# Attention heads in groups of 8 by 4 batches instead of 16, expert units 8 heads sooner, expert-weight rests by adding DMAs

**Profile.** The page is one execution under the profiler, slowest core; times in us unless marked ns, Lnnn a source line. Parts: engine busy times, 40 slices in busy tenths (PEclk is TensorE's granted clock), DMA queues, the critical chain, the costliest instruction groups (busy, mean ns, idle before and its releaser), DMA issues.

```text
span 224.6 us, 2881 instructions
## 1 busy us (share of the span) xinstructions
PE 201.6 (90%) x844; PEld 143.9 (64%) x844; DVE 158.0 (70%) x309; ACT 91.5 (41%) x216; POOL 153.9 (69%) x185
## 2 busy tenths in 40 slices
PE   6788996794798899978999999989999899999994
PEld 6644662361475677745786776757876588788882
DVE  2757999989969784793868684796757837453334
ACT  3583695001932268036532222333531335744320
POOL 2197999999918699908819899929541555646860
PEclk9999999999999999999999999999999999999999
DMA  6899100200000004000000000000000000000001
GB/s 171 326 398 371 73 0 6 93 0 1 0 3 0 0 0 117 23 0 3 25 0 0 23 3 26 23 0 0 26 0 23 1 26 23 23 0 23 26 23 47
DMA packets 7166, 10.83 MB, mean 48 GB/s; under 512 B 1168, under 2 KB 5488, under 8 KB 7152
## 3 DMA queue, kind: packets, MB, share of 16 engines
q1 hardware_dynamic: 7152, 10.66, 14.0%
HBM read 8.56 MB, written 2.10 MB: 47 GB/s over the span
## 4 chain that ended last, share of the span: by engine, by line
PE 56%; DVE 18%; POOL 10%; issue 9%; ACT 4%; DMA 2%; DVEq 0%; SPq 0%; POOLq 0%; ACTq 0%
PE Y L660 13%; PE M L679 8%; PE M L681 8%; PE M L680 8%; PE Y L661 6%; POOL kv L291 5%; DVE mixT L798 5%; PE T L642 3%; POOL w_sb L377 3%; DVE z_sb L789 2%; PE R L704 2%; PE Y L679 2%; PE Y L680 2%; PE Y L681 2%; DVE stats L811 2%
## 5 line engine op out<-in xcount | busy, mean ns | idle before, releaser
L291 POOL TENSOR_TENSOR kv<-vT,cT 128x512 f32<-128x512 f32 x63 | 67.7, 1096 | 18.4 <-ACT vT L500 18.3
L660 PE MATMUL Y<-kv,toep 128*128 128x512 f32 x128 | 66.3, 599 | 10.0 <-DVE z_sb L789 4.9
L425 POOL TENSOR_TENSOR we_f<-we_f,ge 128x256 f32<-128x256 f32 x60 | 44.0, 734 | 33.8 <-issue 15.3
L789 DVE TENSOR_TENSOR z_sb<-Y,cT 128x512 f32<-128x512 f32 x64 | 42.9, 684 | 23.4 <-PE Y L661 23.4
L679 PE MATMUL M<-we_hi,xnT_hi 128*128 128x512 f32 x98 | 43.2, 441 | 3.9 <-DVE we_f L876 2.3
L661 PEld LDWEIGHTS Y<-kv,toep 128*128 128x128 f32 x128 | 24.2, 189 | 30.7 <-issue 30.7
L798 DVE TENSOR_REDUCE mixT<-z_sb 128x256 f32<-128x2304 f32 x16 | 40.7, 2544 | 1.1 <-PE T L642 0.8
L681 PE MATMUL M<-we_hi,xnT_lo 128*128 128x512 f32 x98 | 38.5, 393 | 0.0
L680 PE MATMUL M<-we_lo,xnT_hi 128*128 128x512 f32 x98 | 38.4, 392 | 0.0
L661 PE MATMUL Y<-kv,toep 128*128 128x256 f32 x128 | 38.0, 379 | 0.0
L660 PEld LDWEIGHTS Y<-kv,toep 128*128 128x128 f32 x128 | 23.0, 189 | 17.3 <-POOL kv L291 8.5
(11 more groups left out here) (94 smaller groups left out, 264.0 us busy)
## 6 DMA issues: line engine op xcount, KB each, us to landing
cT<-in_ctxt SPq DMA_DIRECT2D x4, 512.0 KB, 4.4
toep<-in_toep SPq DMA_DIRECT2D x4, 512.0 KB, 7.1
we_f<-in_we SPq DMA_DIRECT2D x2, 1024.0 KB, 12.7
out<-we_f SPq DMA_DIRECT2D x16, 128.0 KB, 1.7
x_sb<-in_x SPq DMA_DIRECT2D x3, 512.0 KB, 8.6
x_sb<-in_x SPq DMA_DIRECT2D x2, 256.0 KB, 3.6
be_f<-in_be SPq DMA_DIRECT2D x12, 8.0 KB
bias_row<-in_bias SPq DMA_DIRECT2D x1, 64.0 KB, 5.2
```

Source lines behind the costliest of these rows:

```text
L291: return eng.tensor_tensor(kv[:, h % KVS], vi, cj, ALU.mult)
L425: pool.tensor_tensor(acc2[:, g % 2, b], acc2[:, g % 2, b], ge[:, n % GES], ALU.add).then_inc(sum_s, 1)
L660: pe.matmul(y, toep[:, h, 0:P], m, start=True, stop=False)
L789: dve.tensor_tensor(z_sb[:, q % 2, h % QH, :, :, 0:J], Y[(H * g + h) % Y_BANKS][:].rearrange("p n (j i) -> p n j i", i=J), ci.broadcast_to ...
```

**Starting point.**

- time, median of 3: 226.67 us (226.22 to 227.68)
- the profiled execution's own time: 226.6 us
- its span in the profile: 224.6 us
- busy PE, DVE, POOL, ACT: 201.6, 158.0, 153.9, 91.5 us
- granted TensorE clock: 1.000 over the span
- first convolution begins (chain of waits): 16.22 us
- chain that ended last, shares: PE 56%, DVE 18%, POOL 10%, issue 9%, ACT 4%

**Task.**

```python
def xattn(v, k, bias, x1, x2, num_heads):           # v = layernorm(x), x1 = x2 = ctx
    vr, x1r, x2r = (t.reshape(B, H, num_heads, L) for t in (v, x1, x2))   # H = 16, num_heads = 8
    kv = vr[:, :, :, None, :] * x2r[:, :, None, :, :]
    k_f = rfft(k, n=2 * L)
    y = irfft(rfft(kv, n=2 * L) * k_f[None, :, None, None, :], n=2 * L)[..., :L]
    y = y + kv * bias.reshape(H, num_heads)[None, :, :, None, None]
    return einsum('bhijl,bhil->bhjl', y, x1r).reshape(B, D, L)

def ffn(x, Wr, We, be):
    w, sel = top_k(einsum('bsd,de->bse', x, Wr), 2)
    gate = einsum('bsk,bske->bse', softmax(w), one_hot(sel, E))
    for e in range(E):
        out = out + gate[..., e:e + 1] * (einsum('bsd,df->bsf', x, We[e]) + be[e])

x = x + tanh(g_xattn[0]) * xattn(layernorm(x), k, fside_S2_0, ctx_2048, ctx_2048, 8)
x = x + tanh(g_ffn[0]) * ffn(layernorm(x), Wr, We, be)
```

**Change tried.**

- A group is now 8 heads of 4 batches, two tiles of 128 rows (4 batches by 32 channels each): 8 groups of 8 heads and 8 expert units. The transposes, layer norms, routers and gates work on half as much at a time, twice as often. x, the context and the output are laid out on the host for it.
- The units begin at slot 20 (8 + 12) and the last 20 run alone; there are 84 slots and not 92.
- we_lo: ScalarE writes minus the rounded weights (two experts at a time, beside we_hi), and two DMAs issued by GpSimd at its slots 12 and 16 add the float32 weights onto it, four experts each. The eight subtractions of VectorE and GpSimd are gone.
- The context stays in SBUF for all groups; loads are smaller and in another order (the expert weights in four parts). The first tiles, the Toeplitz matrices of the first heads and the warm-up (16 + 4 transposes for 24 + 8) are smaller.
- The two transpose banks T are taken in turn by whole stages; the two reductions of a group run at slots 4 and 8 after its start.

```diff
-HALF = 2
-BH = BG // HALF
-QUADS = 4
-QH = H // QUADS
-UNITS = BG * E // 2
+QH = 4
+QS = QH * J
+TILES = B * S // P
+NT = 2
+G = TILES // NT
+HG = NT * QH
+HEADS = G * HG
+PER_TILE = E // 2
+UNITS = NT * PER_TILE
 LAG = 12
-SLOTS = H + LAG + G * UNITS
+FIRST_UNIT = HG + LAG
+SLOTS = FIRST_UNIT + G * UNITS
-WARM_UP, WARM_MORE = 24, 8
+WARM_UP, WARM_MORE = 16, 4
-AT_V = (10, 1)
-AT_BIASED, AT_SKIP, AT_SKIP_SUM = (11, 1), (12, 1), (15, 1)
-AT_MIX, AT_RESIDUAL, AT_ROOT1, AT_NORM1 = (4, -1), (4, -1), (5, -1), (6, -1)
-AT_XN, AT_ROUND, AT_REST = (9, -1), (9, -1), (8, -1)
-AT_ROUTE, AT_TOP, AT_GATES, AT_GATES_T = (10, -1), (10, -1), (11, -1), (14, -1)
-AT_BIAS0, AT_START0, AT_BIAS1, AT_START1 = (15, -1), (15, -1), (1, -2), (1, -2)
-WE_ROUND, WE_REST, WE_ODD = 4, 12, 9
-REDUCE_LATER = 4
+AT_V, AT_BIASED, AT_SKIP, AT_SKIP_SUM = (-5, 5), (-4, 6), (0, 8), (-1, 8)
+AT_MIX, AT_RESIDUAL, AT_ROOT1, AT_NORM1 = (12,), ((12,), (13,)), (13,), (14,)
+AT_XN, AT_ROUND, AT_REST = (17,), (17,), (16,)
+AT_ROUTE, AT_TOP, AT_ROUND_GATES, AT_GATES_T, AT_BIAS = (18,), (18,), (20,), (22,), (23,)
+POOL_GATES, POOL_GATES_REST = (24,), (25,)
+AT_REDUCE, POOL_NINTH = ((4,), (8,)), ((5,), (9,))
+AT_TANH, AT_GAINS, WE_ROUND, WE_REST, OTHER_REST = 2, 4, 7, (12, 16), 17
...
 # sync: the loads
+            for k in range(2):
+                for n in range(LB):
+                    es_ = slice(E // 2 * k, E // 2 * (k + 1))
+                    sp.dma_start(we_f[:, n, es_], we[es_, P * n:P * (n + 1)].rearrange("e p f -> p e f")).then_inc(we_in[k][n], 16)
...
 # gpsimd
-                if slot in range(WE_REST, WE_REST + 2 * WCH, 2):
-
-                    n = (slot - WE_REST) // 2
-                    if n % 2 == 0:
-                        pool.wait_ge(we_hi_s, n + 1)
-                        pool.tensor_tensor(piece(we_lo, n), piece(we_f, n), piece(we_hi, n), ALU.subtract).then_inc(we_lo_s, 1)
+                if slot in WE_REST:
+
+                    k = WE_REST.index(slot)
+                    es_ = slice(E // 2 * k, E // 2 * (k + 1))
+                    pool.wait_ge(we_in[k][0], 16)
+                    pool.wait_ge(we_in[k][1], 16)
+                    pool.wait_ge(we_neg_s, WE_PARTS * (k + 1))
+                    pool.dma_start(we_lo[:, :, es_], we_f[:, :, es_], accum_op=ALU.add).then_inc(we_lo_s[k], 16)
...
 # scalar
-                if 0 <= slot - WE_ROUND < WCH:
-                    n = slot - WE_ROUND
-                    act.wait_ge(we_in[n // (WCH // LB)], 16)
-                    act.activation(piece(we_hi, n), piece(we_f, n), ACT.Copy).then_inc(we_hi_s, 1)
+                if 0 <= slot - WE_ROUND < LB * WE_PARTS:
+                    k, n = divmod(slot - WE_ROUND, LB)
+                    act.wait_ge(we_in[k // 2][n], 16)
+                    act.activation(experts(we_hi, n, k), experts(we_f, n, k), ACT.Copy).then_inc(we_hi_s, 1)
+                    act.activation(experts(we_lo, n, k), experts(we_f, n, k), ACT.Copy, scale=-1.0).then_inc(we_neg_s, 1)
...
 # tensor, unit
-                if g == 0 and u == 0:
-                    pe.wait_ge(we_lo_s, WCH // 2)
-                    pe.wait_ge(we_odd_s, WCH // 2)
+                if k < PER_TILE:
+                    pe.wait_ge(we_hi_s, LB * (q + 1))
+                    pe.wait_ge(we_lo_s[q // 2], 16)
...
 # vector
-                if slot in range(WE_ODD, WE_ODD + WCH, 2):
-                    n = slot - WE_ODD + 1
-                    dve.wait_ge(we_hi_s, n + 1)
-                    dve.tensor_tensor(piece(we_lo, n), piece(we_f, n), piece(we_hi, n), ALU.subtract).then_inc(we_odd_s, 1)
```

More of the change, by code:

```diff
@@ L77 @@
-WE_ROUND, WE_REST, WE_ODD = 4, 12, 9
-REDUCE_LATER = 4
[L81 to L89, removed]
+TAIL = HEADS - FIRST_UNIT + 1
+TAIL_BANKS = (1, 3, 4, 2, 0)
+WARM_UP, WARM_MORE = 16, 4
+WE_PARTS = E // 2
+AT_STATS, AT_ROOT, AT_SCALES, AT_NORM = ((-11, 0), (-10, 0)), (-10, 0), (-9, 2), (-9, 2)
@@ L92, in unit_at, with due, first_due @@
+def due(slot, at):
+    if len(at) > 1 and slot == at[1]:
+        return (1,)
+    g, h = divmod(slot - at[0], HG)
+    return (g,) if h == 0 and 0 <= g < G and (g > 1 or len(at) == 1) else ()
+def first_due(slot, at, first):
+    return due(slot, at) + ((0,) if slot == first else ())
 def unit_at(slot):
-    k = slot - H - LAG
+    k = slot - FIRST_UNIT
     return (divmod(k, UNITS),) if 0 <= k < G * UNITS else ()
 def unit_bank(k):
-    return k % UNIT_BANKS if k < TAIL else (k - TAIL) % (UNIT_BANKS + Y_BANKS)
+    return k % UNIT_BANKS if k < TAIL else TAIL_BANKS[(k - TAIL) % len(TAIL_BANKS)]
@@ L120, with scale_count, turn_of, turn_count @@
 V, MIX, XN = "v", "mix", "xn"
-TURNS = [(V, 0)]
+TURNS = [(V, 0, t) for t in range(NT)]
 for _slot in range(SLOTS):
     for _kind, _at in ((MIX, AT_MIX), (XN, AT_XN), (V, AT_V)):
[L124 to L134, removed]
+        TURNS += [(_kind, _g, 0) for _g in due(_slot, _at)]
+def scale_count(g, t):
+    return NT + g if g else t + 1
+def turn_of(kind, g, t):
+    return TURNS.index((kind, g, t if (kind, g) == (V, 0) else 0))
+def turn_count(kind, g, t=0):
+    return turn_of(kind, g, t) + 1
 def build(nc, x, bias, ctxt_in, g_xattn, g_ffn, toep_in, wr, we, be, out):
@@ L206, in build @@
[L206 to L211, removed]
+        mv = sb("mv", [P, TILES, 2])
+        sd = sb("sd", [P, TILES])
+        rstd = sb("rstd", [P, TILES])
+        shift = sb("shift", [P, TILES])
+        v_sb = sb("v_sb", [P, NT, L])
@@ new lines, in build @@
+        vbT = sb("vbT", [P, NT, LB, BG, QS])
+        w_sb = sb("w_sb", [P, NT * NB * QH, J])
+        u_sb = sb("u_sb", [P, 2, NT, NB, QH])
+        vT = sb("vT", [P, 2, NT, LB, BG, QS])
+        cT = sb("cT", [P, G, NT, LB, BG, QS])
+        kv = sb("kv", [P, KVS, NB, J, J])
+        z_sb = sb("z_sb", [P, 2, QH, NB, J, J + 1])
+        mixT = sb("mixT", [P, 2, NT, NB, QH, J])
+        x1 = sb("x1", [P, 2, NT, L])
+        stats1 = sb("stats1", [P, NT, 6])
+        mv1 = sb("mv1", [P, NT, 2])
@@ new lines, in build @@
+        sd1 = sb("sd1", [P, NT])
+        rstd1 = sb("rstd1", [P, NT])
+        shift1 = sb("shift1", [P, NT])
+        xn = sb("xn", [P, NT, L])
+        xnT_hi = sb("xnT_hi", [P, 2, NT, LB, P], F32R)
+        xnT_lo = sb("xnT_lo", [P, 2, NT, LB, P], F32R)
+        logits_hi = sb("logits_hi", [P, NT, E])
+        logits = sb("logits", [P, NT, E])
+        top8 = sb("top8", [P, NT, 8])
+        idx8 = sb("idx8", [P, NT, 8], U32)
+        diff = sb("diff", [P, NT])
+        tdiff = sb("tdiff", [P, NT])
@@ L212, in build @@
+        wts = sb("wts", [P, NT, TOP])
+        hit = sb("hit", [P, NT * TOP, E])
+        gk = sb("gk", [P, NT, TOP, E])
+        gate = sb("gate", [P, 2, NT, E])
+        gate_parts = sb("gate_parts", [P, PARTS, NT, E])
+        gate_r = sb("gate_r", [P, NT, E], F32R)
+        gateT = sb("gateT", [PARTS * NT * E, P], F32R)
+        acc, acc2 = we_f[:, 0], we_f[:, 1]
         ge = sb("ge", [P, GES, F])
-        Y = [bank(f"Y{n}", [P, LB * BG, PAIR]) for n in range(Y_BANKS)]
+        Y = [bank(f"Y{n}", [P, NB, PAIR]) for n in range(Y_BANKS)]
@@ L216, in build @@
         M = [bank(f"M{n}", [P, 2, F]) for n in range(UNIT_BANKS)]
[L217 to L222, removed]
+        T = [bank(f"T{n}", [P, NT * LB, P]) for n in range(2)]
+        R = bank("R", [P, NT * F])
+        x_tile_in = [sem(f"x_tile_loaded{t}") for t in range(NT)]
+        x_in = [sem(f"x_loaded{n}") for n in range(G // 2)]
@@ L223, in build @@
         cT_in = [sem(f"ctxT_loaded{g}") for g in range(G)]
-        toep_s = [sem(f"toep_loaded{q}") for q in range(QUADS)]
-        we_in, wr_in, g_in = [sem(f"we_loaded{n}") for n in range(LB)], sem("wr_loaded"), sem("gains_loaded")
+        toep_s = [sem(f"toep_loaded{n}") for n in range(5)]
+        we_in = [[sem(f"we_loaded{k}_{n}") for n in range(LB)] for k in range(2)]
+        wr_in, g_in, bias_in = sem("wr_loaded"), sem("gains_loaded"), sem("bias_loaded")
         ident0, ident_s = sem("ident_zeroed"), sem("ident_ready")
@@ L228, in build @@
         iota_s, eps_s, tanh_s, gains_s = sem("iota_ready"), sem("eps_ready"), sem("tanh_ready"), sem("gains_ready")
-        we_odd_s = sem("we_lo_odd_ready")
-        we_hi_s, we_lo_s = sem("we_hi_ready"), sem("we_lo_even_ready")
+        we_neg_s = sem("we_lo_begun")
+        we_hi_s, we_lo_s = sem("we_hi_ready"), [sem(f"we_lo_ready{k}") for k in range(2)]
         wr_hi_s, wr_lo_s = sem("wr_hi_ready"), sem("wr_lo_ready")
@@ L252, in build @@
         start_s, add_s = sem("bias_copied"), sem("unit_added")
-        acc_s, gated_s, sum_s, total_s = sem("acc_half_added"), sem("unit_gated"), sem("gated_summed"), sem("row_total_ready")
-        last_s = sem("last_row_begun")
+        acc_s, gated_s, sum_s, total_s = sem("acc_half_added"), sem("unit_gated"), sem("gated_summed"), sem("tile_total_ready")
+        last_s = sem("last_tile_begun")
         m_s = sem("unit_ready")
-        out_s = [[sem(f"out_stored{n}_{b}") for b in range(BG)] for n in range(2)]
```

(201 more changed lines are left out.)

472 lines of the change are left out of this document (202 added, 270 removed).

**Effect.** New time over old: 1.1375, so slower.

The change makes the kernel slower: 261.28 us median (257.15 to 261.59) against 227.18 us before, ratio 1.1375 with a 95% interval of 1.1255 to 1.1494. The ratio leaves out runs with an unusually low clock, which the median holds, so it corresponds to about 258 us. The profiled execution took 257.15 us, its span 255.3 us.

The account below looks back on a forecast made before the run. VectorE and GpSimd bound the kernel until the first expert unit, TensorE after it; a first unit 18.5 us sooner, less 9, 2.5 and 1 us, takes 6 us off 226.67: 220.5 us predicted, range 215.5 to 226.

Parts of the forecast that it names:

- About 1 us in waits: Behind the first unit: more, smaller stages may cost TensorE about 1 us in waits.
- The first unit at about 48 us: Head of the kernel: units start 8 heads sooner, so the first begins at about 48 us, 18.5 sooner than 66.69.
- the way to the other side: Before the first unit: slow or late adding DMAs hold units and heads some 10 us, about 230 us; slower by over 1% 0.08.
- 1.80 us a head: Before the first unit: 28 heads take 50.5 us from 16.22 us, and 20 heads are reckoned at the same rate.
- about one: Kernel start: smaller first loads and warm-up let the heads start about a microsecond sooner.
- The scaling: Before the first unit: 20 heads at the old 1.80 us each, with VectorE and GpSimd full there.
- The 3 us that leave VectorE: Before the first unit: the rests of the weights leave VectorE, making the first unit some 3 us sooner.
- What lies behind the first unit: From first unit to end: TensorE stays full; 8 more heads, half a group's transposes and routing, and waits are added.
- 9, 2.5 and 1 more: Behind the first unit, in us: about 9 for 8 heads, 2.5 for half a group's transposes and routing, 1 for waits.
- the forecast's gain of 6 us: Whole kernel: net 18.5 - 9 - 2.5 - 1 = 6 us off 226.67.

**Why the prediction was wrong.**

**The main cause.** The change folds a 16-slot cycle of stages into 8 slots, and small stages on which TensorE waits now stand, on engines that work in order, behind larger work of other groups. On GpSimd the gates stand behind the skip product of a later group, which waits 5.9 us for VectorE (TensorE loses 2.8 us); on ScalarE the copy of the transposed gates falls into the same slots as work of both layer norms (TensorE loses up to 2.5 us more). A group of 8 heads takes 30.0 us so. With these stages put first in their slots (one step of the gates a slot sooner), and nothing else, a group takes 25.6 us and the kernel 233.2 us, ratio 1.0277 and not 1.1375: 11 of the 13.75 points. With GpSimd's DMA issues and small rests put later as well it takes 227.5 us, 1.0023. This is shown by the runs.

**"About 1 us in waits" for the smaller stages: the step that failed worst.** The prediction added 1 us for TensorE's waits on more, smaller stages, and this term of the sum had no row behind it. In the changed kernel TensorE waits 24.8 us for gates (14.1 for their parts, 10.7 for their transposed copy). In the kernel before it had waited for them once:

```profile
PE R L710 <- POOL gate_parts L405: 1.4, 1, 1.4
```

The prediction looked at how long the stages take and not at which slot of the 8 they fall on.

**The first unit at about 48 us: wrong, by two terms.** It began at 58.1. First, GpSimd stood 6.7 us at the second adding DMA for ScalarE's negations, with TensorE idle for 8.1 us. The prediction had named this as the way to the other side, with the heads standing still for 10 us and about 230 us in all, and gave it too little chance. Issuing the two DMAs and GpSimd's small rests later, and nothing else, brought the unit to 52.2 us and the kernel from a ratio of 1.1375 to 1.1147: this wait was real, and a sixth of the loss.

Second, the remaining 4 us: the prediction took 1.80 us a head, from 28 heads between 16.22 us and the first unit, and scaled it to 20. But 16.22 us is where the fourth head begins; the first convolution of the kernel before is this one, from its timeline:

```profile
11.02 1.10 PE L660 MATMUL Y<-kv,toep 128*128 128x512 f32 x2 [0.69 <-DVE kv L291]
```

So a head took 1.99 us ((66.69 - 11.02) / 28). The same sum with this start and this rate gives 46.8 us: the start that was 5.2 us too late and the rate that was too low nearly cancel, which is luck. The start also came 3.4 us sooner in the changed kernel (7.6 us) and not about one. Above all, a head did not get cheaper: with the DMA issues later it took about 2.2 us ((52.2 - 8.5) / 20). The scaling supposed that VectorE stays full. In that run it was busy 16.9 of 20 us from 20 to 40 us and 8.5 of 10 from 40 to 50, and TensorE's longest waits ahead of the first unit were for the second layer norm (2.5 us) and for the router's weight rests on GpSimd (2.2 us). How the 4 us divide between such waits was not tried.

**The 3 us that leave VectorE: no gain at the first unit.** With the DMA issues later and the weight rests by adding DMAs the first unit came at 52.2 us; with the subtractions back on VectorE and GpSimd, and the gate stages put first as well, at 52.0. The kernel took 0.8 points more with the subtractions. The adding DMAs as such are not slow: 8.0 us to land, 1.2 to 1.35 us of GpSimd for each issue. That GpSimd issues them is why the kv products came to stand behind the wait: the Trainium skill, page "DMA: Bandwidth & Descriptors", section "SWDGE vs HWDGE vs iDMA", has per-element accumulation in a DMA only from GpSimd. No run here tried another engine.

**What lies behind the first unit: right to about 3 us once the waits are gone.** The prediction's terms put the end of the span about 170 us behind the first unit (157.9 before, and 9, 2.5 and 1 more). In the changed kernel it was 197.2 us (255.3 - 58.1). With the gate stages first and the DMA issues later it was 173.6 us in the profiled execution (228.2 - 54.6), and with the subtractions back 174.0 (226.0 - 52.0). So 8 heads more behind the first unit cost about what was said, and the forecast's gain of 6 us is eaten by these 3 us and by the later first unit: 52 to 54.6 us and not 48.

**The clock makes such waits dearer, and not by their sum.** Of a group of the changed kernel (96.5 to 126.5 us) TensorE idled 5.4 of 30.0 us and was busy 24.6, at a granted clock of 1.00. With only the gates put first on GpSimd the 2.8 us waits vanished, but the remaining ones, for the transposed copy, grew from 2.5 to 3.3 us; behind them the expert matmuls took 0.63 us and not 0.39, the granted clock of a group fell to 0.89, TensorE was busy 27.4 us of it, and the kernel gained only 0.8 points. With only the copy put first on ScalarE the 2.8 us wait was left; the clock of two groups was 0.90 and 0.95, TensorE was busy 27.4 and 26.0 us, and the gain was 4.4 points. With both, the clock of a group was 1.00, TensorE idled 1.0 of 25.6 us, and the gain was 11.0.

The Trainium skill, page "TensorE: Matmul & The Clock Gate", section "HAM oscillation — how this bites in real kernels", tells of a kernel that goes cold again in every tile because it waits there; by that rule a wait costs its own length and the slow matmuls behind it, in each group anew. The run with only the gates first agrees (30.7 us in each of four groups with the wait of 3.3 us, 25.6 with one of 1.0). The changed kernel agrees only in part: two of its groups with a 2.8 us wait in each passed at 0.94 and 0.95, two at 1.00. What decides between these was not shown.

**What to carry to other kernels.**

When a cycle of stages gets shorter, write down for every in-order engine which stages now share a slot, and put those on which the busiest engine waits first in it. Scaling a head's average rate holds only while the same engine stays full; count it from the first head itself, and look at the first group's own chain. Where two waits stand in series, take both away before judging either, since the one left can grow and pull the clock down.

**What the runs showed of the hardware.**

With the gates put first, a wait of 3.3 us of TensorE once in 30.7 us was enough to bring the matmuls behind it to 0.63 from 0.39 us for 5 to 6 us. The length of a wait alone does not tell: with only the transposed copy put first, a wait of 2.82 us was followed by matmuls of 0.63 us at 66 us and by matmuls of 0.40 us at 125 us, and in the changed kernel, with two waits of 2.8 and 2.5 us, a group could pass at a mean clock of 1.00 (96.5 to 126.5 us). Two 1 MB adding DMAs from SBUF to SBUF, four experts each, landed 8.0 us after their issue.
